# Padding indices of a gather list: out of range with a bound, or row zero without one

### Which function is being tuned?

```python
h = relu(layernorm(x))
for Wl, b, Wr in layers:                     # three times
    agg = segment_sum(h[src], dst) / max(deg, 1)
    h = leaky_relu(agg @ Wl.T + b + h @ Wr.T, 0.01)
x = x + h
h = relu(layernorm(x)) @ W
e = leaky_relu(a_s[src] + a_d[dst], 0.2)     # a_s = h @ att_src, a_d = h @ att_dst
alpha = softmax of e over the edges of each target
x = x + segment_sum(h[src] * alpha) + bias
```

### What does the change do?

In the lists, a place without an edge now holds 0 in `idx`, made with one VectorE operation where there were two. The gathers of rows no longer give a bound.

```diff
                     for w in s.new:
                         eng.indirect_dma_start(out=rows[:, s.win[w], 0:width], out_offset=None, in_=table,
                                                in_offset=bass.IndirectOffsetOnAxis(
-                                                   ap=idx[:, s.w + w:s.w + w + 1], axis=0),
-                                               bounds_check=NPAD - 1, oob_is_err=False
+                                                   ap=idx[:, s.w + w:s.w + w + 1], axis=0)
                                                ).then_inc(row_ld[s.q], 16)
...
             op(eng.scalar_tensor_tensor(dst_f[:, :, :], dst_f[:, :, :], 1.0, filled[:, :, :], ALU.add, ALU.mult))
-            op(eng.tensor_scalar(src_f[:, :, :], filled[:, :, :], -FAR, FAR, ALU.mult, ALU.add))
-            op(eng.tensor_tensor(src_f[:, :, :], src_f[:, :, :], src_i[:, :, :], ALU.add))
+            op(eng.tensor_tensor(src_f[:, :, :], filled[:, :, :], src_i[:, :, :], ALU.mult))
```

### Where does the old version spend its time?

How to read it: one execution, slowest core, us unless ns; L and a number is a source line. 1 busy time by engine, 2 the same in 40 slices (tenths; PEclk the granted TensorE clock), 3 DMA queues, 4 the chain that set the end, 5 groups by cost and what they waited for, 6 DMA issues and landing times. The chain is left out here.

```text
span 2992.8 us, 51088 instructions
## 1 busy us (share of the span) xinstructions
PE 2024.0 (68%) x12376; PEld 1752.0 (59%) x12376; DVE 1959.1 (65%) x8223; ACT 1405.2 (47%) x3711; POOL 1727.2 (58%) x1706
## 2 busy tenths in 40 slices
PE   0003887887884777777685889888996465555565
PEld 0002666676774666656574777777775454555565
DVE  7985444444552445445463888888886677777777
ACT  4691333333331222222231555555556676777676
POOL 1006666666655666666646666666662566666664
PEclk9998989888986888888996999999997789888778
DMA  6683666666764667666674888888886466666665
GB/s 215 233 288 106 198 203 193 204 203 194 206 200 116 201 203 210 199 204 200 204 225 119 229 233 235 229 228 230 231 227 174 117 160 156 158 158 157 158 153 144
DMA packets 597894, 576.03 MB, mean 192 GB/s; under 512 B 80647, under 2 KB 558509, under 8 KB 597568
## 3 DMA queue, kind: packets, MB, share of 16 engines
q1 hardware_dynamic: 402272, 337.58, 38.4%
q0 software_dynamic: 54208, 105.85, 15.7%
q10 hardware_dynamic: 141120, 129.32, 12.8%
HBM read 372.40 MB, written 207.75 MB: 194 GB/s over the span
## 5 line engine op out<-in xcount | busy, mean ns | idle before, releaser
L635 POOL DMA_INDIRECT rows<-tab,idx x1251 | 1287.1, 1029 | 823.8 <-issue 375.3
L853 PE MATMUL bank<-mask,rows 128*128 128x128 f32 (+1 forms) x3528 | 691.7, 337 | 133.6 <-issue 87.2
L1269 DVE TENSOR_TENSOR sage<-bank,sage 128x256 f32<-128x256 f32 x588 | 246.5, 419 | 760.4 <-remote 466.3
L853 PEld LDWEIGHTS bank<-mask,rows 128*128 128x128 f32 x3528 | 595.7, 211 | 194.4 <-issue 131.0
L635 POOL DMA_INDIRECT rows<-tab_c,idx x417 | 419.6, 1006 | 306.1 <-issue 120.2
L723 ACT ACTIVATE sage<-bank,b_col 128x256 f32<-128x256 f32 x392 | 184.6, 471 | 717.0 <-remote 405.6
L1249 DVE TENSOR_SCALAR mask<-iota,dcol 128x256 f32<-128x256 f32 (+1 forms) x1251 | 390.8, 342 | 0.1
L878 PE MATMUL bank<-sage,wcat 128*128 128x256 f32 x784 | 264.4, 422 | 37.9 <-issue 32.8
L887 PE MATMUL bank<-ident,sage 128*128 128x128 f32 x784 | 173.7, 307 | 163.2 <-issue 106.1
L954 PE MATMUL bank<-ident,mask 128*128 128x128 f32 x784 | 159.8, 339 | 183.2 <-issue 91.8
L887 PEld LDWEIGHTS bank<-ident,sage 128*128 128x128 f32 x784 | 148.5, 202 | 223.0 <-issue 199.7
(11 more groups left out here) (220 smaller groups left out, 3402.4 us busy)
## 6 DMA issues: line engine op xcount, KB each, us to landing
sage<-inv_d SPq DMA_DIRECT2D x588, 128.0 KB
turned<-sage ACTq DMA_DIRECT2D x392, 128.0 KB
tab<-sage ACTq DMA_DIRECT2D x392, 128.0 KB
sage<-turned SPq DMA_DIRECT2D x392, 128.0 KB
tab_c<-sage ACTq DMA_DIRECT2D x196, 132.0 KB
own_w<-tab_c SPq DMA_DIRECT2D x196, 132.0 KB
tab<-sage SPq DMA_DIRECT2D x49, 512.0 KB, 3.8
xin<-tab SPq DMA_DIRECT2D x196, 128.0 KB
```

Of the source, the lines that this page charges most:

```text
L635: eng.indirect_dma_start(out=rows[:, s.win[w], 0:width], out_offset=None, in_=table, in_offset=bass.IndirectOffsetOnAxis(ap=idx[:, s.w + w ...
L853: m = eng.matmul(to[:, a:b], rows[:, s.win[w], 0:D], mask[:, s.mw[w], c:c + b - a], start=(w == 1), stop=(w == 2))
L1269: eng.tensor_tensor(agg_t[:, o.r, :], ps[:, 0:TILE], own_t[:, o.v, :], ALU.add).then_inc(S["sum_v"], 1)
```

### What were the times without the change?

| what | value |
|---|---|
| time, median of 3 | 2998.12 us (2992.49 to 2999.51) |
| the profiled execution: its own time, and its span | 2994.52 us, 2992.8 us |
| busy: PE, DVE, POOL, ACT | 2024.0, 1959.1, 1727.2, 1405.2 us |
| mean granted clock of TensorE | 0.885 of full speed |
| gathers on POOL, three layers of means | 1251 of 1029 ns |
| gathers on POOL, attention layer | 417 of 1006 ns |
| DMA, all queues | 576.03 MB, 192 GB/s |

### What was expected?

The prediction took POOL's issue of gathers to be near the limit wherever POOL need not wait. It summed -17 us for cheaper gathers and +10 us for transfer to 7 us faster, 2991 us, range 2958 to 3026.

### What happened to the run time?

Run time went down by 2.2%.

The changed kernel takes 2929.12 us (median of 8 executions, 2925.19 to 2931.18) where the kernel before took 2993.62 us beside it (8 executions, 2991.17 to 3000.7). The ratio is 0.9778, with a 95% interval of 0.9768 to 0.9789: 64.5 us, or 2.2%, faster. The span of the profiled execution falls from 2992.8 to 2930.9 us.

The account below looks back on a forecast made before the run.

Parts of the forecast that it names:

- the price of the bound: POOL's gathers of rows: the bound was taken to cost 20 ns each, 33 us over 1668 gathers.
- The waits: POOL waiting for used tiles, remote and PE waits at least 350 us: only part of a cheaper gather's saving reaches the end.
- the gather's share: POOL's gathers without the bound: about half of 33 us saved, 17 us, was held to lie on the path.
- The transfer: Queue q0: filled places add 7 MB, some 32 us of DMA span if never idle, a third counted, 10 us.
- The way given for a slower end: Queue q0: whole gathers of one row hold it up, all 32 us on the path, 3030 us; slower had chance 0.26.

### Why was the prediction wrong?

**The main cause.** The gain is that of a register move which the bound, given as a constant, put ahead of each of the 1668 gathers. With the bound kept and its register set once, the kernel took 2883.83 us beside 2957.6 us, a ratio of 0.9751, with the gathers at 997 ns as before; the change as made has 0.9778. Fetching row zero, with the bound and its moves kept, left the time as it was: a ratio of 0.9997. Where POOL resumes after a wait for TensorE, here called a restart, its first gather started 0.755 us behind the signal with the moves and 0.259 us without them. In the kernel before, the move itself held that wait: by the median it started 24 ns behind the signal, and the gather 731 ns behind the move.

The Trainium skill, in "Advanced Engine Details and Errata", section "Sequencer Loop", tells that an engine's instruction is pushed into a queue and waits there for its semaphores, while a control instruction is carried out by the sequencer itself. The trace agrees as far as this: without the move the gather holds the wait itself and starts 0.259 us after the signal, with it 0.755 us. One run goes beyond it. With a POOL memset between each tile's wait and its first gather, to hold the wait, the move could have gone ahead by that reading; but it still stood 33 ns behind the signal and the gather 733 ns behind the move, and the restart stayed at 0.766 us.

**The step that failed** is the price of the bound. The prediction put it at 20 ns a gather ("I take 20 ns for the bound") and at nothing besides, because the gathers of the preparation, which carry no bound, have "the same 0.30 us of issue between two". The price was sought in the length of the gather and in the idle time inside an unbroken row of gathers, and there the move is hidden: half of all moves stand 2.7 us or more before their gather, while other gathers run, and the idle is 0.30 us with and without them. It is not hidden after a wait, where it cost 0.5 us. The waits were in the prediction, but as time in which a cheaper gather would be lost; they were the place where the bound cost most. About 250 gathers of the kernel before follow an idle time of 0.5 us or more; at 0.5 us each they make, as an estimate, some 125 us of POOL. The time fell by 64.5 us with the change and by 73.8 us with the bound in a register, a little over half of that.

**The size of the gather's share** was off as well. The bound costs 51 ns in the instruction (997 to 946 ns), not 20, and more than the 40 ns that were held to be the most: gathers of 98 indices in the preparation were no measure, since with no bound on either side they stay at about 960 ns and the gathers of 128 rows come to 946. But these 51 ns were worth nothing that shows, where half of the cheaper issue was counted on the path: without the moves, the kernel with gathers of 997 ns had a ratio of 0.9751, and the one with gathers of 946 ns, which fetches row zero as well, 0.9778. With four memsets ahead of each unbounded gather the step from gather to gather was back near the bounded one, 1.296 us against 1.303, and the kernel still had a ratio of 0.9852.

**The transfer** was reckoned right in bytes, 6.9 MB more. The time of the queue's packets grew by some 49 us on the mean engine, where 32 us had been reckoned from the bytes. Of these, 10 us were put down for the end, and with row zero fetched and the bound and its moves kept the ratio was 0.9997, -0.9 us, with 5.3 us faster to 3.6 us slower as the interval. Whether the fetching costs something once the moves are gone is not shown: the change's ratio is 0.0027, some 8 us, above that of the bound in a register, and it differs from that kernel by the fetched rows and the shorter gathers together; no run took them apart. The way given for a slower end, windows of one row holding up the queue, did not show: with the unfilled places spread over other rows the ratio was 0.9766, where row zero has 0.9778.

So the direction was right, but by luck: neither of the two terms, -17 us for shorter gathers and +10 us for transfer, shows in the runs, and the term that carried the -64.5 us was not in the sum. Over the kernels that were run, the ratio follows the restart and not the step: 0.975 to 0.978 at 0.26 us, 0.978 to 0.979 at 0.30 to 0.33, 0.985 at 0.40, and 1.000 to 1.002 at 0.75 to 0.77.

**What stays open.** That taking the moves away brings the gain is shown; that it does so by way of the restarts rests on the ordering above and on where the moves stand in the traces. The run with the bound in a register changed the restart and left length and step, but no run made the restart half a microsecond longer without a move. Why a move seldom passes a memset that waits for a signal was not found. Why about half of a restart's delay reaches the end was not found. TensorE's granted clock is higher in the faster kernels (0.885 of full speed before, 0.903 after, 0.911 with the bound in a register), and its busy time 36 us lower after than before; how much of this is cause and how much follows from shorter pauses was not separated.

### What carries over to other kernels?

Look at the sequencer's own instructions beside an engine's, by source line: here a 29 ns register move ahead of a gather was hidden in an unbroken row and went with half a microsecond more after a wait. An operand that never changes belongs in a register that is set once, ahead of the loop. And before a saving per instruction is multiplied by its count, ask whether the engine resumes or continues there: here 51 ns in each of 1668 gathers were worth nothing that shows, and 0.5 us in some 250 restarts went with a gain of 2%.

### What did the runs show of the hardware that was not expected?

- A register move of POOL seldom passed an instruction that waited for a signal of TensorE: with a POOL memset holding the wait, the move stood behind the signal in 147 of 152 restarts. A gather did not need the signal to be made ready: behind four memsets, of which the first held the wait, it started 0.397 us after the signal, against 0.755 us with a move.
- Up to two POOL memsets of 128x1 ahead of a gather lay within the 0.30 us of issue between two gathers: the step stayed at 1.25 us. Four brought it to 1.296 us.
- Fetching the rest of a window's 128 rows, 6.9 MB more and often one row again and again, left the end where it was in the kernel with the bound and its moves (0.9997), though the queue's packets took 17.7% of the span there, against 15.7% in the kernel before.
- TensorE's signals come in bunches. In the kernel before, the semaphore times of the trace show three signals that the sums of a tile are done, at 1202.64, 1202.82 and 1203.00 us, 0.18 us apart, while the matmuls of one such sum take 1.04 us in the timeline; VectorE, ScalarE and the loads of SyncE all start within 0.1 us of the first. The last such sum ahead of them ends by the timeline at 1200.93 us. The recorded ends of matmuls are thus not when others learn of them. The Trainium skill, in "Perfetto Trace Analysis", section "Tensor Engine Instruction (MATMUL, LD_WEIGHTS)", says that this end is an estimate and not observed. These rows are in line with that, though a signal held up on its way would look the same. What holds the signals back was not found.
